# A four-layer graph network: last layer with its two products swapped, biases as weight rows, the message bias added by VectorE

## The diff under test

Layer 3 sums over the neighbours first and multiplies by the weights second. `scaled_norm` writes `FS`, the normalized input already scaled by `dis`, straight from `Z2`; `own_loops` adds the unit matrix to the diagonal blocks of the loaded adjacency; four products of 512 columns give the sums with the features on the partitions, ScalarE copies them to `G3`, and four products with the weights give the result by nodes. The transposes, their copy, the scaling to `HS` and the later sum are gone; `third_norm` stays for the residual and stands later in VectorE's order.

The biases of the two linear products are folded: features that are normalized add up to zero, so the last feature is replaced by a one (by `dis` in `FS`), its weight row is taken off the other rows once at the start, and the bias stands in its place. The message bias is no product either: VectorE's new `message_sum` adds it while it moves the product from PSUM to `MSG`, and ScalarE's ReLU then runs in place. All three bias products on TensorE are gone. In the ending the same functions are put in a similar order.

```diff
--- before.py
+++ after.py
@@ -91,9 +88,8 @@
         X_IN = sb("X_IN", [P, N])
-        ADJF = sb("ADJF", [P, C, N])
-        ADJM = sb("ADJM", [P, C, N])
-        ADJR = sb("ADJR", [P, C, N])
+        ADJF_ALL, ADJM_ALL, ADJR_ALL = (sb(n, [P, C * (N + P)]) for n in ("ADJF", "ADJM", "ADJR"))
+        ADJF, ADJM, ADJR = (a[:, 0:C * N].rearrange("p (c n) -> p c n", c=C) for a in (ADJF_ALL, ADJM_ALL, ADJR_ALL))
         ADJN = sb("ADJN", [P, C, N])
...
@@ -226,6 +219,11 @@
             return ADJF if n["last"] else ADJM if n["drain"] else ADJR
+
+        def own_entries(n):
+
+            a = ADJF_ALL if n["last"] else ADJM_ALL if n["drain"] else ADJR_ALL
+            return a[:, :].rearrange("p (c m) -> p c m", c=C)[:, :, 0:P]
         def query_bank(n):
...
@@ -455,12 +453,12 @@
             def messages(n):
-                act.wait_ge(ev["msg_done"], n["f"])
-                A(MSG[:, :, :], chunked(F0), ACT.Relu).then_inc(ev["msg_ready"], 1)
+                act.wait_ge(ev["msg_sum"], n["f"])
+                A(MSG[:, :, :], MSG[:, :, :], ACT.Relu).then_inc(ev["msg_ready"], 1)
             def first_norm_by_features(n):
                 act.wait_ge(ev["x1t_done"], n["m"])
-                A(X1T[:, :], query_bank(n)[:, :], ACT.Copy).then_inc(ev["x1t_ready"], 1)
+                A(X1T[0:P - 1, :], query_bank(n)[0:P - 1, :], ACT.Copy).then_inc(ev["x1t_ready"], 1)
             def degrees(n):
...
@@ -492,9 +490,9 @@
                 A(T[:, 19, :], T[:, 18, :], ACT.Tanh).then_inc(ev["tanh_ready"], 1)
-            def third_norm_by_features(n):
-                act.wait_ge(ev["x3t_done"], n["r"])
-                A(X3T[:, :], third_norm_bank(n)[:, :], ACT.Copy).then_inc(ev["x3t_ready"], 1)
+            def last_sums(n):
+                act.wait_ge(ev["agg3_done"], n["r"])
+                A(G3[:, :], last_sums_bank(n)[:, :], ACT.Copy).then_inc(ev["gt_ready"], 1)
             def summed_messages(n):
...
@@ -530,9 +528,9 @@
                     first_norm(n)
+                if mid:
+                    first_norm_by_features(n)
                 messages(n)
-                if mid:
-                    first_norm_by_features(n)
                 if rear:
...
@@ -542,16 +540,16 @@
                     act.wait_ge(ev["a1_23"], n["m_prev"])
-                    sigmoids(n, 0, 1)
+                    sigmoids(n, 0, 2)
                 if rear:
...
                 if mid:
-                    sigmoids(n, 1, C)
+                    sigmoids(n, 2, C)
                 if not isinstance(t, int) or t >= 3:
                     output(16 * (n["r_prev"] - 1), n["r_prev"])
-                if rear:
-                    third_norm_by_features(n)
                 summed_messages(n)
+                if rear:
+                    last_sums(n)
                 convolved(n)
...
@@ -624,6 +622,7 @@
             V.memset(H1H[:, :].bitcast(F32), 0.0)
+            V.memset(X1T[96:P, :], 1.0)
             V.memset(H1L[:, :].bitcast(F32), 0.0).then_inc(s_set, 1)
...
@@ -707,11 +706,8 @@
             dve.wait_ge(s_plain_w, 48)
-            V.tensor_copy(PICK[:, :], PICK_F[:, :])
-            V.tensor_copy(RB[:, :, :], ROWS[0:64, :, :]).then_inc(s_rows, 1)
-            dve.wait_ge(s_rows, 1)
-            V.tensor_tensor(RB[32:64, :, :], ROWS[32:64, :, :], RB[32:64, :, :].bitcast(F32),
-                            ALU.subtract).then_inc(s_rows, 1)
+            V.tensor_tensor(WF[:, P:5 * P], WF[:, P:5 * P], W[:, W_SPLIT:W_SPLIT + 4 * P], ALU.subtract).then_inc(
+                s_less, 1)
             dve.wait_ge(s_rest_w, 16)
...
@@ -792,6 +788,11 @@
                 last.then_inc(ev["a0_ready"], 1)
+            def message_sum(n):
+                dve.wait_ge(ev["msg_done"], n["f"])
+                V.tensor_tensor(MSG[:, :, :], chunked(F0), ROWS[:, :].unsqueeze(1).to_broadcast([P, C, P]),
+                                ALU.add).then_inc(ev["msg_sum"], 1)
+
             def leaky(n):
...
@@ -871,10 +872,23 @@
                 V.tensor_tensor(DM[:, :], DIS[:, :], MASK[:, :], ALU.mult).then_inc(ev["dm_ready"], 1)
-            def scaled_linear(n):
-                dve.wait_ge(ev["hlin_done"], n["r"])
-                V.tensor_tensor(HS[:, :, :], chunked(hlin_bank(n)), spread(DIS[:, :]), ALU.mult).then_inc(
-                    ev["hs_ready"], 1)
+            def own_loops(n):
+                dve.wait_ge(ev["agg2_done"], every(n["r"]))
+                V.tensor_tensor(own_entries(n), own_entries(n), IDENT[:, :].unsqueeze(1).to_broadcast([P, C, P]),
+                                ALU.add).then_inc(ev["own_added"], 1)
+
+            def scaled_norm(n):
+
+
+                dve.wait_ge(ev["ln2_rstd"], n["r"])
+                dve.wait_ge(ev["dis_ready"], n["r"])
+                V.tensor_tensor(D[:, 3, :], RSTD[:, ROW[2], :], DIS[:, :], ALU.mult).then_inc(ev["scale_ready"], 1)
+                dve.wait_ge(ev["scale_ready"], n["r"])
+                dve.wait_ge(ev["agg3_done"], n["r_prev"])
+                V.tensor_copy(FS[:, :, P - 1], DIS[:, :])
+                for c in range(C):
+                    V.tensor_scalar(FS[:, c, 0:P - 1], Z2[:, c, 0:P - 1], NMEAN[:, 2, c:c + 1], D[:, 3, c:c + 1],
+                                    ALU.add, ALU.mult).then_inc(ev["fs_ready"], 1)
             def rest_of_messages(n):
...
@@ -908,17 +922,14 @@
                     ev["xcl_ready"], 1)
-            def last_sum(n):
-                dve.wait_ge(ev["agg3_done"], every(n["r"]))
-                V.tensor_tensor(RES[:, :, :], chunked(K1), HS[:, :, :], ALU.add).then_inc(ev["res_ready"], 1)
-
             def last_residual(n):
-                dve.wait_ge(ev["res_ready"], n["r"])
+                dve.wait_ge(ev["hlin_done"], every(n["r"]))
                 dve.wait_ge(ev["dm_ready"], n["r"])
                 dve.wait_ge(ev["out_ready"], every(n["r_prev"]))
-                V.tensor_tensor(RES[:, :, :], RES[:, :, :], spread(DM[:, :]), ALU.mult).then_inc(
+                V.tensor_tensor(RES[:, :, :], chunked(K1), spread(DM[:, :]), ALU.mult).then_inc(
                     ev["res_scaled"], 1)
                 dve.wait_ge(ev["res_scaled"], n["r"])
+                dve.wait_ge(ev["x3_ready"], every(n["r"]))
                 V.scalar_tensor_tensor(Z3[:, :, :], RES[:, :, :], 0.0, X3[:, :, :], ALU.max, ALU.add).then_inc(
...
@@ -1018,22 +1025,24 @@
                 masked0(n)
+                message_sum(n)
                 if mid:
...
                     degree_guard(n)
+                    own_loops(n)
                     ball_factor(n)
...
                 if rear:
+                    scaled_norm(n)
+                if mid:
+                    attention23(n)
+                if rear:
                     third_norm(n)
-                if mid:
-                    attention23(n)
-                if rear:
                     degree_mask(n)
-                    scaled_linear(n)
                 rest_of_messages(n)
...
@@ -1156,12 +1164,10 @@
                 return last
-            def rows_of(out, row, tile, wgt):
-
-                mm(out[:, :], PICK[0:64, :], RB[:, row, :], start=True, stop=False, skip_group_check=True)
+            def rows_of(out, tile, wgt):
+
                 for c in range(C):
-                    last = mm(cols(out, c), cols(tile, c), wgt, start=False, stop=(c == C - 1),
-                              skip_group_check=True)
+                    last = mm(cols(out, c), cols(tile, c), wgt, start=True, stop=True)
                 return last
...
@@ -1261,15 +1267,15 @@
                 if not n["last"]:
-                    pe.wait_ge(ev["res_ready"], n["r_prev"])
+                    pe.wait_ge(ev["res_scaled"], n["r_prev"])
                 aggregate_nodes(lambda c: support_bank(n, c), adjacency(n), FX, ev["agg2_done"])
...
                 mm(query_bank(n)[:, :], plain(F_Q), X1T[:, :], start=True, stop=True).then_inc(ev["q_done"], 1)
-                pe.wait_ge(ev["msg_ready"], n["f"])
+                pe.wait_ge(ev["msg_sum"], n["f"])
                 mm(F0[:, :], plain(F_K), X1T[:, :], start=True, stop=True).then_inc(ev["k_done"], 1)
-                rows_of(K0, 1, X1T, plain(F_LIN)).then_inc(ev["x_done"], 1)
+                rows_of(K0, X1T, plain(F_LIN)).then_inc(ev["x_done"], 1)
             def attention(n):
...
@@ -1297,14 +1303,6 @@
                 gate(F0, True, True, [(weight(W_HH + 2 * P), xt)])
-            def third_norm_by_features(n):
-                transposed(third_norm_bank(n), lambda c: third_norm_of(n)[:, c, :], ev["x3_ready"], n["r"], n["drain"]).then_inc(ev["x3t_done"], 1)
-
-            def last_linear(n):
-                pe.wait_ge(ev["x3t_ready"], n["r"])
-                pe.wait_ge(ev["q_raw"], n["m"])
-                rows_of(hlin_bank(n), 2, X3T, plain(F_OUT)).then_inc(ev["hlin_done"], 1)
-
             def attention_degree(n):
...
@@ -1317,11 +1315,21 @@
                 gate(F1, True, False, [(weight(W_HH), xt)]).then_inc(ev["x_used"], 1)
-            def last_aggregation(n, chunks=range(C)):
```

(137 more changed lines are left out.)

## The program it belongs to

```python
# layer 0, in part
msg = relu(x @ w_msg.T + b_msg)
x_nmp = einsum('bnm,bmd->bnd', exp(-dist) * mask, msg)
# layer 1, in part
X = leaky_relu(node_feats @ W_lin + b_lin)
# layer 3: H is the layer-normed output of layer 2
A_hat = A + eye(N)
dis = (A_hat.sum(axis=-1) + 1e-8) ** (-0.5)
A_norm = dis[:, :, None] * A_hat * dis[:, None, :]
H_lin = einsum('bni,oi->bno', H, W) + b
out = relu(einsum('bnm,bmo->bno', A_norm, H_lin) * mask[:, :, None])
```

## Baseline

| what | value |
| --- | --- |
| time, median of 3 | 843.41 us (840.2 to 845.59) |
| profiled execution: its time, its span | 844.44 us, 842.5 us |
| granted TensorE clock, mean over the span | 0.978 of full speed |
| TensorE matmuls busy | 792.6 us (94%) |
| VectorE busy | 559.8 us (66%) |
| ScalarE busy | 434.5 us (52%) |
| GpSimd busy | 140.7 us (17%) |
| shares of the chain of waits | TensorE 77%, VectorE 15%, issue 3%, ScalarE 3% |

### One profiled run, no edit

How to read it: one execution, slowest core, us unless ns; L and a number is a source line. 1 busy time by engine, 2 the same in 40 slices (tenths; PEclk the granted TensorE clock), 3 DMA queues, 4 the chain that set the end, 5 groups by cost and what they waited for, 6 DMA issues and landing times.

```text
span 842.5 us, 12623 instructions
## 1 busy us (share of the span) xinstructions
PE 792.6 (94%) x4048; PEld 585.6 (70%) x4048; DVE 559.8 (66%) x1850; ACT 434.5 (52%) x941; POOL 140.7 (17%) x166
## 2 busy tenths in 40 slices
PE   5999999999999999999999999999999999998854
PEld 3657777676877767687776768777676877766654
DVE  7255677676667767666775766678576676856665
ACT  5263728356373835628374562837457283743441
POOL 0000212211121211112121211112121111212221
PEclk9999999999999999999999999999999999999876
DMA  6332321413332141423214133321413322111000
GB/s 213 112 113 100 113 89 51 138 51 125 100 112 90 40 157 50 124 100 112 77 50 155 54 118 106 112 71 54 151 61 112 112 101 76 48 51 63 1 13 25
DMA packets 46584, 75.84 MB, mean 90 GB/s; under 512 B 4064, under 2 KB 12768, under 8 KB 46432
## 3 DMA queue, kind: packets, MB, share of 16 engines
q1 hardware_dynamic: 46560, 75.55, 26.3%
HBM read 71.35 MB, written 4.19 MB: 90 GB/s over the span
## 4 chain that ended last, share of the span: by engine, by line
PE 77%; DVE 15%; issue 3%; ACT 3%; POOL 1%; DMA 0%; SPq 0%; DVEq 0%; POOLq 0%; ACTq 0%
PE CONV L1202 19%; PE K L1171 18%; PE F L1289 6%; PE C L1282 6%; PE F L1211 5%; PE K L1163 4%; PE C L1211 3%; PE F L1163 2%; PE C L1216 2%; DVE Z L938 2%; PE F L1271 2%; PE K L1269 2%; PE K L1161 2%; PE K L1156 1%; DVE ST L943 1%
## 5 line engine op out<-in xcount | busy, mean ns | idle before, releaser
L1202 PE MATMUL CONV<-H1H,WH 128*128 128x512 f32 x272 | 119.5, 439 | 7.4 <-DVE H1L L693 7.3
L1202 PE MATMUL CONV<-H1H,WL 128*128 128x512 f32 x272 | 107.3, 394 | 0.0
L1202 PE MATMUL CONV<-H1L,WH 128*128 128x512 f32 x272 | 107.2, 394 | 0.0
L314 POOL TENSOR_TENSOR RSTD<-VEPS,POW 128x4 f32<-128x4 f32 x48 | 49.6, 1033 | 294.1 <-DVE VEPS L675 294.1
L1202 PEld LDWEIGHTS CONV<-H1H,WH 128*128 128x128 f32 x272 | 51.4, 189 | 26.2 <-issue 16.3
L511 ACT ACTIVATE R<-F,BG 128x512 f32<-128x512 f32 x16 | 11.0, 688 | 102.9 <-PE F L1211 102.9
L437 ACT ACTIVATE BIG<-C 128x512 f32<-128x512 f32 x64 | 37.9, 594 | 45.7 <-PE C L1282 45.7
L1202 PEld LDWEIGHTS CONV<-H1L,WH 128*128 128x128 f32 x272 | 51.4, 189 | 12.0 <-issue 3.8
L1202 PEld LDWEIGHTS CONV<-H1H,WL 128*128 128x128 f32 x272 | 51.2, 188 | 11.8
L1282 PE MATMUL C<-QT,KT 128*128 128x512 f32 x128 | 59.4, 605 | 0.0
L1171 PEld LDWEIGHTS K<-XS,BIG 128*128 128x128 f32 x496 | 57.8, 192 | 1.3
(11 more groups left out here) (242 smaller groups left out, 1806.0 us busy)
## 6 DMA issues: line engine op xcount, KB each, us to landing
ADJF<-in_adjT SPq DMA_DIRECT2D x16, 1024.0 KB, 5.2
ADJN<-in_adj SPq DMA_DIRECT2D x16, 1024.0 KB, 6.9
ADJM<-in_adjT SPq DMA_DIRECT2D x15, 1024.0 KB, 5.2
ADJR<-in_adjT SPq DMA_DIRECT2D x14, 1024.0 KB, 5.2
X_IN<-in_xT SPq DMA_DIRECT2D x16, 256.0 KB, 2.6
out<-OUT SPq DMA_DIRECT2D x16, 256.0 KB, 2.3
BIG<-in_weights SPq DMA_DIRECT2D x1, 1088.0 KB, 5.3
ROWS<-in_rows SPq DMA_DIRECT2D x1, 768.0 KB, 6.5
```

Source lines behind the costliest of these rows:

```text
L314: nc.gpsimd.tensor_tensor(RSTD[:, row, :], VEPS[:, row, :], POW[:, 0, :], ALU.pow).then_inc(ev[f"ln{layer}_rstd"], 1)
L1202: last = mm(CONV[:, :], w[:, W_CONV2 + k * P:W_CONV2 + (k + 1) * P], h[:, k:k + N], start=(k == 0 and i == 0), stop=(k == TAPS - 1 and i = ...
```

## Timing with the edit

Faster: a run takes 2.7% less time than it did.

The changed kernel takes 820.14 us (819.74 to 821.67) beside 842.75 us (840.2 to 845.59) of the kernel before: a ratio of 0.9734, 95% interval 0.97 to 0.9769. The medians are 22.6 us apart, the spans of the profiled executions, 817.6 and 842.5 us, 24.9 us; the places are counted in the latter.

The account below looks back on a forecast made before the run. TensorE was taken to set the pace for some 42 of about 49 us per loop slot. Biases 19, transposes 6 and sums 2 make 27 us; with start 1.5 and ending 1 to 2, 30 us less: 814 us, 807 to 824.

Parts of the forecast that it names:

- TensorE sets the pace for 42 of the 49 us of a slot: Loop slot: waits run through TensorE's products without a gap for some 42 us; the last 7 us hang on ScalarE and VectorE.
- A full slot loses 1.87 us: Full loop slot: three bias products save 1.3 us, layer 3's transposes 0.44 and the neighbour sums 0.14.
- No wait opens: Loop slot: new VectorE and ScalarE work delays nothing; the scaled input is ready near 605.5 us, wanted near 607.
- The message sum and the later degree sums fit in the idle time of VectorE and ScalarE: Loop slot: 0.7 us message sum precedes 4 us idle; degree sums slip 1.7 us, 1.39 idle; keys still precede attention.
- The start gains 1.5 us by the shorter preparation of the biases: Program start: one subtraction of 0.7 us replaces the 1.76 us split of the bias rows and a shorter copy, saving 1.5 us.
- The last biases of slot 15 save as in the loop: Slot 15, behind the full slots: its bias products count at the loop's price, within 19 us for all biases.
- The ending gains 1 to 2 us: Ending: fewer products and one VectorE step less, but one graph's sums precede the next one's support; saves 1 to 2 us.

## Review

### Why the prediction was right, and where its sum was not

**The main cause of the measured outcome: TensorE, which sets the pace of a loop slot, has 1.9 us less on its path per slot, and 13 such slots give 24.75 of the 24.9 us between the two profiled spans.** With three products of zeros and four transposes put back for those that the change took out, and nothing else undone, the kernel took 843.9 us beside 843.49 of the kernel before (ratio 1.0005, 0.9987 to 1.0022), and a slot 49.15 us beside 49.33. Of the 0.18 us that are left the turned sums, 3.43 us instead of 3.57, make 0.14. The turned layer, the folded biases and the sum on VectorE pay because TensorE sheds work; in the loop the rest of the rearrangement is worth next to nothing by itself, and costs nothing.

**Point by point.** The prediction said 814 us, 807 to 824, faster by 30 us; the kernel took 820.14.

- *TensorE sets the pace for 42 of the 49 us of a slot*: right from the transposes of layer 1 on, where a product of zeros among the linear products lengthened each slot by its whole 0.63 us. Ahead of them it held by a narrow margin only, as the third point shows.
- *A full slot loses 1.87 us*: the slot lost 1.91, but the match is of two errors. The price of a bias product was mis-sized: taken as its own 0.42 us, it is 0.63 us, because the four products behind it took 1.09 us and take 0.89 without it. So TensorE shed 3 x 0.63 for the biases, 0.44 for the transposes and 0.14 for the turned sums, 2.47 us a slot.
- *No wait opens*: this step was wrong. TensorE now reaches the transposes of layer 1 before ScalarE has their input, the first norm, ready, and waits 0.42 us there in each slot. The trace before showed how close it was: the first norm ended at 587.25 us and the transposes started at 587.41. Counted from the reset gate, the transposes now start at 15.03 us instead of 15.12, and the products behind them at 15.52 instead of 15.55. The message bias, removed ahead of that point, is therefore worth almost nothing: put back as a product of zeros it cost 0.04 us a slot, while the same product behind the transposes cost 0.63. The sum by place is 0.63 + 0.63 + 0.44 + 0.14 + 0.04 = 1.88 us, beside 1.91 measured. The wait comes from ScalarE's order: with the copy of the input moved from before the first norm to behind it the wait fell from 6.3 us in total to 0.9, a slot from 47.42 to 47.04 us, and the kernel took 814.57 us.
- *The message sum and the later degree sums fit in the idle time of VectorE and ScalarE*: right; TensorE does not wait for the keys, which the later degree sums were to delay, in any loop slot.
- *The start gains 1.5 us by the shorter preparation of the biases*: it gained nothing, the first gate came at 37.93 us instead of 37.69. TensorE had products of the convolution and the distances to do meanwhile and had waited only 0.3 us for the bias rows. That wait and the first bias product, 0.63 us, were all that could be gained, and they did not arrive either: from TensorE's first product (7.65 us before, 7.89 after) to the first gate it is 30.04 us in both kernels, because the first product of squares took 2.08 us instead of 1.12 and the products of the convolution behind it started 0.43 us apart instead of 0.23 (last section). The duration of a preparation was counted where its wait was wanted.
- *The last biases of slot 15 save as in the loop*: the step to its gate grew by 1.66 us. In that slot the new order puts the 3.4 us of neighbour sums ahead of the gate; before, they stood behind it. Moved behind it again, into a wait of TensorE, they made the step 2.66 us shorter and the kernel took 815.79 us.
- *The ending gains 1 to 2 us*: from the last gate to the end it took 78.40 us instead of 79.85, but 79.14 to 79.69 in three runs that leave this stretch as the change has it, so that a gain is not shown. The start and slot 15 are about 5 us of the predicted 30.

**What is not settled.** Why the products behind a bias product are slower was not isolated. With a product of zeros ahead of the messages' four products their weights were loaded only as the first of them started, at 564.24 us; without it the load came 0.24 us earlier than the product (562.78 and 563.02). The removed product differs from the four in its type, fp32r, and has 64 rows where they have 128. The type alone does not explain it: without the product of zeros the four stand right behind an fp32r product of 128 rows, and their weights come early. That points to the 64 rows, but no run had the product with 128. The Trainium skill ("TensorE: Matmul & The Clock Gate", section "Step-by-step: what each phase is for") says that TensorE pulls a weight load ahead of a running product when row groups don't conflict or it goes to the background buffer; the late load fits a case where it could not be pulled ahead, and no run here shows why it could not.

### What to carry to other kernels

Price a product that is to go by the step of the whole group around it, not by its own row: here a 0.42 us bias product carried 0.2 us more in the group behind it. Where one engine sets the pace by a narrow margin, ask for each piece of removed work which hand-off from another engine lies next behind it; the piece pays only up to the slack of that hand-off (here some 0.04 us of the 0.63 came through), and moving one short copy out of the other engine's queue can then be worth more than the removed product. A preparation gains what its consumer waited, not what it lasted.

### What the runs showed of the hardware

- Products that start on a wait lose their overlap with the products ahead. The four transposes of layer 1 count 0.44 us in the chain of waits in a stream of products, and 0.66 us where they start on their input, after 0.38 us of idle as after 0.03 us (with the input's copy moved). From the start of the first to the start of the next group it is 0.43 and 0.49 us: the transposes themselves are little longer, but the first no longer starts while the product ahead of it ends.
- Each of the two loads of ScalarE's tables in a slot took 1.28 us, and behind the one ahead of the first norm the next activation began 0.02 us after its end. The Trainium skill ("ScalarE: Activation LUTs", section "What ACT_TABLE_LOAD costs") gives about 1283 ns for the load, which agrees, and about 1380 ns of draining besides, which this place in the trace does not show.
- At the start of the program the first product of squares took 1.12 us in the kernel before and 2.08 us in the changed one, with a granted clock of 1.00 (the upper level, 2.4 GHz) in the rows of both, and TensorE idle for 0.78 us ahead of it in both. The products of the convolution behind it started 0.23 us apart before and 0.43 us apart, up to 15.95 us, after. So products of one form took nearly twice the time while the granted clock of the profile read 1.00; the cause stays open.
